# The silu product of q and k kept in its PSUM bank, in a language model tower

## The edit

The product is written back to the bank that it read; both splits read the bank; and whoever writes a bank next waits for the low half (`qk_lo`) instead of tanh and product. VectorE's wait for the high half of block j - 2 falls away. The tile `qk32` stays allocated and is used only while the kernel starts.

```diff
@@ TensorE, qk_proj
                 elif j >= 3:
-                    pe.wait_ge(th_ok, blocks(b, c0, j - 3))
-                    pe.wait_ge(qk32_ok, blocks(b, c0, j - 3))
+                    pe.wait_ge(qk_lo, blocks(b, c0, j - 3))
@@ TensorE, end of q_phase
-                pe.wait_ge(th_ok, blocks(b, c0, 5))
-                pe.wait_ge(qk32_ok, blocks(b, c0, 5))
+                pe.wait_ge(qk_lo, blocks(b, c0, 5))
@@ TensorE, tile_scores, before the token projection into mma
-                        pe.wait_ge(th_ok, blocks(b, c, 2 * H - 2))
-                        pe.wait_ge(qk32_ok, blocks(b, c, 2 * H - 2))
+                        pe.wait_ge(qk_lo, blocks(b, c, 2 * H - 2))
...
@@ ScalarE
             def qk_split(b, c0, j):
-                dst, src = (kT, qT)[j // H], qk32[:, j % 2, :]
+                dst, src = (kT, qT)[j // H], qk_bank(j)[:, :]
                 act.wait_ge(qk32_ok, blocks(b, c0, j))
@@ VectorE
             def silu(b, c0, j):
-                dst = qk32[:, j % 2, :]
+                dst = qk_bank(j)[:, :]
                 dve.wait_ge(th_ok, blocks(b, c0, j))
-                if j >= 2:
-                    dve.wait_ge(qk_hi, blocks(b, c0, j - 2))
                 V.scalar_tensor_tensor(dst, th[:, j % 2, :], 1.0, qk_bank(j)[:, :], ALU.add, ALU.mult).then_inc(qk32_ok, 1)
 
             def qk_split(b, c0, j):
-                dst, src = (kT, qT)[j // H], qk32[:, j % 2, :]
+                dst, src = (kT, qT)[j // H], qk_bank(j)[:, :]
```

More of the change, by code:

```diff
@@ L702, in a_phase @@
                     if t == 1:
-                        pe.wait_ge(th_ok, blocks(b, c0, 2 * H - 1))
-                        pe.wait_ge(qk32_ok, blocks(b, c0, 2 * H - 1))
+                        pe.wait_ge(qk_lo, blocks(b, c0, 2 * H - 1))
                     elif t == 2 or not nxt:
@@ L717, in a_phase @@
                         elif t == 2:
-                            pe.wait_ge(th_ok, blocks(b, c0, 2 * H - 2))
-                            pe.wait_ge(qk32_ok, blocks(b, c0, 2 * H - 2))
+                            pe.wait_ge(qk_lo, blocks(b, c0, 2 * H - 2))
                         else:
```

## What the kernel has to compute

```python
h = rms_norm(concat(unigram[x], ngram[hash2(x)], ngram[hash3(x)]) @ W_tok + b) * norm_w   # K = 1536
y = layernorm(h)
q, k = silu(y @ Wq), silu(y @ Wk)          # the stage that changes
v, ld = y @ Wv, log_sigmoid(y @ Wf)
o = lightning_attention_with_scalar_decay(q, k, v, ld)   # chunks, running state per head
h = h + rms_norm(o) * norm_attn @ Wo
h = h + ternary_ffn(quantise(layernorm(h)))
```

## Where the time went without the edit

| | before |
|---|---|
| median of 3 runs | 1761.35 us (1757.92 to 1761.95) |
| the profiled execution's own span | 1762.9 us |
| PE busy | 1525.1 us, 87% |
| DVE busy | 1307.6 us, 74% |
| POOL busy | 891.6 us, 51% |
| ACT busy | 760.5 us, 43% |
| chain that ended last | DVE 35%, PE 27%, issue 14%, ACT 11%, POOL 6%, DMA 5% |

### Its profile

How to read it: one execution, slowest core, us unless ns; L and a number is a source line. 1 busy time by engine, 2 the same in 40 slices (tenths; PEclk the granted TensorE clock), 3 DMA queues, 4 the chain that set the end, 5 groups by cost and what they waited for, 6 DMA issues and landing times.

```text
span 1762.9 us, 29017 instructions
## 1 busy us (share of the span) xinstructions
PE 1525.1 (87%) x9783; PEld 798.3 (45%) x9845; DVE 1307.6 (74%) x2158; ACT 760.5 (43%) x1550; POOL 891.6 (51%) x1088
## 2 busy tenths in 40 slices
PE   2788989899998999979888998989999899898965
PEld 1345444454544545444443544445454454544532
DVE  3678777687767868677786877869786787868764
ACT  2344443453534444343543544344453444434441
POOL 2427364373726637354562737447372664736352
PEclk9999999899999999999998999999999999999987
DMA  8826354353544636344462635536354463634311
GB/s 215 184 47 124 84 95 107 72 118 84 99 98 84 124 69 119 80 96 103 84 129 58 117 84 96 114 76 115 84 102 95 84 124 70 121 81 95 72 25 33
DMA packets 405638, 170.23 MB, mean 97 GB/s; under 512 B 380608, under 2 KB 380672, under 8 KB 405504
## 3 DMA queue, kind: packets, MB, share of 16 engines
q1 hardware_dynamic: 390088, 118.07, 35.8%
q0 software_dynamic: 15360, 50.34, 11.2%
q10 hardware_dynamic: 56, 0.00, 0.0%
HBM read 59.29 MB, written 16.78 MB: 43 GB/s over the span
## 4 chain that ended last, share of the span: by engine, by line
DVE 35%; PE 27%; issue 14%; ACT 11%; POOL 6%; DMA 5%; SPq 1%; DVEq 0%; POOLq 0%; ACTq 0%
DVE cs L939 6%; PE mma L225 4%; PE mma L227 4%; PE mma L226 4%; DMA catT<-cs 4%; DVE qk L981 4%; POOL cat L396 3%; PE mmb L225 3%; DVE qT L986 3%; PE mmb L227 2%; PE mmb L226 2%; DVE bst L949 2%; DVE kT L986 2%; DVE kd L1143 2%; DVE xn L1043 2%
## 5 line engine op out<-in xcount | busy, mean ns | idle before, releaser
L225 PE MATMUL mma<-wt,catT 128*128 128x512 f16 x768 | 307.2, 400 | 55.8 <-DMA catT<-cs 44.5
L226 PE MATMUL mma<-wt,catT 128*128 128x512 f16 x768 | 305.8, 398 | 0.0
L227 PE MATMUL mma<-wt,catT 128*128 128x512 f16 x768 | 304.8, 397 | 0.0
L441 POOL TENSOR_TENSOR lda<-before,ldp 128x1024 f16<-128x1024 f16 x64 | 140.7, 2228 | 287.0 <-DVE ldp L1005 287.0
L939 DVE SCALAR_TENSOR_TENSOR cs<-cat,cs 128x512 f16<-128x512 f32 x192 | 212.3, 1106 | 35.6 <-ACT cs L789 35.6
L396 POOL DMA_INDIRECT cat<-n_L_tok_ngram_table_dram,idx_now x128 | 135.6, 1060 | 34.2 <-issue 31.8
L225 PEld LDWEIGHTS mma<-wt,catT 128*128 128x128 f16 x768 | 78.2, 102 | 148.8 <-issue 47.1
L875 ACT ACTIVATE ointer<-oxb,ex 128x128 f32<-128x128 f32 x224 | 63.8, 367 | 145.9 <-PE sco L227 145.9
L227 PEld LDWEIGHTS mma<-wt,catT 128*128 128x128 f16 x768 | 78.3, 102 | 100.8 <-issue 17.9
L789 ACT ACTIVATE cs<-cat 128x512 f16<-128x512 f32 x192 | 116.0, 618 | 6.7 <-DMA cat<-n_L_tok_ngram_table_dram,idx_now 3.8
L226 PEld LDWEIGHTS mma<-wt,catT 128*128 128x128 f16 x768 | 78.3, 102 | 83.1 <-issue 14.2
(11 more groups left out here) (255 smaller groups left out, 4469.6 us busy)
## 6 DMA issues: line engine op xcount, KB each, us to landing
out_dram<-obuf SPq DMA_DIRECT2D x64, 256.0 KB, 2.1
catT<-cs SPq DMA_TRANSPOSE x192
ktok<-in_L_tok_W_dram SPq DMA_DIRECT2D x8, 256.0 KB, 6.0
cat<-n_L_tok_ngram_table_dram,idx_now POOLq DMA_INDIRECT x128, 4.3
ktok<-kT SPq DMA_TRANSPOSE x128, 2.5
vs<-in_L_tok_W_dram SPq DMA_DIRECT2D x4, 256.0 KB, 7.7
cat<-L_tok_unigram_table_dram,idx_now POOLq DMA_INDIRECT x64, 4.4
vs<-in_L_attn_Wv_dram SPq DMA_DIRECT2D x4, 256.0 KB, 6.6
```

The lines of the kernel that those rows point to most:

```text
L225: nc.tensor.matmul(mm, act_hi, w_hi_, start=first, stop=False)
L226: nc.tensor.matmul(mm, act_hi, w_lo_, start=False, stop=False)
L227: return nc.tensor.matmul(mm, act_lo, w_hi_, start=False, stop=last)
L441: pool.tensor_tensor(lda[:, t, :, :], before[:, :].unsqueeze(1).to_broadcast([P, 2 * H, P]), ldp[:, t, :, :].rearrange("p h g -> p (h g)") ...
```

## Timing with the edit

The edit saved 3.0% of the run time.

The changed kernel takes 1708.28 us (median of 4 runs, 1704.08 to 1715.59) where the kernel before takes 1761.65 us (4 runs, 1757.92 to 1764.74): ratio 0.9702, 95% interval [0.9671, 0.9733], so 53 us or 3.0% faster. The profiled executions spanned 1713.8 us after and 1762.9 us before.

The account below looks back on a forecast made before the run. VectorE was taken to set the pace in the q and k stage. Of 3.2 us per stage off TensorE's waits, about two thirds were carried, 2.2 us x 16 = 35 us, giving 1726 us, range 1706 to 1749 us.

Parts of the forecast that it names:

- VectorE sets the pace there: In the q and k stage, where the change acts, VectorE and not TensorE was said to set the pace.
- the low splits shrink to 0.69 us: VectorE's low splits, given a PSUM input, were expected to take 0.69 us everywhere: 3.4 us less VectorE time per stage.
- The cat splits: On VectorE, these splits were expected to keep two SBUF inputs and their wait; no size was given.
- the longer hold costs TensorE only some tenths: Banks held until the low half is done may stall TensorE some tenths of a us in a block or two per stage.
- The way to the other side: Hold stalls TensorE by half of 1.39 us in two blocks per stage, nothing won: about 22 us lost; slower chance 0.05.
- 3.2 us per stage go from TensorE's waits: Before decays 2.1 us of wait go, and most of the token projection's 1.13 us: 3.2 us per stage.
- only two thirds of it would be carried: Of 3.2 us per stage, about two thirds were carried into kernel time: 2.2 us x 16 = 35 us.
- the gathers that GpSimd starts after lda don't move: GpSimd's gathers after lda were said to stay in place, the reason for carrying about two thirds of 3.2 us.

## Review

### Why the prediction was right, and what it sized too small

**The main cause, shown.** In 15 of the 16 q and k stages two low splits on VectorE, which read two SBUF tiles, took 2.2 to 2.4 us instead of 0.69 us (in the last stage three took 1.0 to 1.2 us), because GpSimd was building lda (8.79 us in four instructions) at that time. Reading the product from PSUM makes them 0.68 to 0.69 us: 2 x 1.69 = 3.4 us less per stage, and the macro tile became 3.16 us shorter on average (104.4 to 101.2 us). The kernel went from 1761.65 to 1708.28 us, ratio 0.9702 [0.9671, 0.9733]. Six runs bear the cause out:

- with the product in PSUM only for the three blocks whose low splits meet lda, the ratio was 0.9681, the whole gain;
- with it there only for the two blocks that met lda before, 0.9778: a third low split slid into the time of lda and took 2.26 us;
- with it there for the six others, 1.0035, no gain;
- with lda cut to 8 of 128 columns, the kernel took 1698.0 us without the change and 1695.0 us with it, two runs that differ by less than each one's own spread: next to nothing is left to win;
- with TensorE's new waits alone, and the product in SBUF, 0.9988, no difference.

The Trainium skill, page "SBUF — State Buffer", section "Who interferes with whom", says that a VectorE instruction with two SBUF inputs contends with a GpSimd instruction that reads SBUF, and one with at most one such input, outside the two-port performance modes, does not. This case agrees: 2.38 us against 0.68 us for the same split beside lda, with the place of one input changed, and 0.69 us with both inputs in SBUF when lda is not being built.

**That VectorE sets the pace there, and that the low splits shrink to 0.69 us.** Right. The forecast was 128 x 0.40 = 52 us of VectorE time; the low splits fell by 52.1 us (from 140.1 to 88.0 us) and VectorE's whole busy time by 45.4 us. The cat splits (low halves of the gathered embedding rows, which have two SBUF inputs) kept their wait in part: in a stage, one takes 1.99 us inside lda after (1.93 us before), the other 1.18 us instead of 1.78 us. What is missing from the 52 us went in the main to instructions that now fall beside GpSimd's: the sum `ksum` went from 0.925 to 1.009 us on average, a small `ct` subtraction from 0.27 to 0.90 us.

**That the longer hold costs TensorE only some tenths.** Right in the changed kernel: 0.24 us at block 5. By itself, with slow splits ahead of it, the hold cost 1.66 and 1.84 us of stall in a stage, and still no time, as those waits only took the place of the later one. The way to the other side (22 us lost, by a longer hold with nothing won at the splits) did not come about; the nearest run to it, with the product in PSUM for the six blocks that did not meet lda, lost 6 us.

**That 3.2 us per stage go from TensorE's waits.** The number was close, 3.16 us measured, but it was read from the wrong waits, and that it fits is in part luck. The forecast took 2.1 us from the wait before the decays and 1.1 us, most of it, from the one before the token projection. The first wait went whole in the stage shown (2.62 us to none); the 33.1 us that the forecast named for the whole kernel were only five waits, the longest 7.1 us. The second wait did not go but grew, from 1.13 to 1.56 us, as the projection now waits for the low half of block 6. So TensorE's decays came 2.56 us earlier after the start of lda and its token projection 2.13 us earlier. Nor do these starts set the time: with TensorE's new waits alone the token projection came 1.28 us later than before, with only three blocks in PSUM 1.25 us earlier than in the changed kernel, and the time stayed what it was in each case (0.9988 of the kernel before; 0.9681 beside 0.9702). What came 3.43 us earlier is VectorE's own walk into the attention stage, from the last low split to `ksum`. As VectorE works in program order, all that it saves ahead of `ksum` starts that stage sooner.

**That only two thirds of it would be carried.** This is the term that was mis-sized. It rested on "the gathers that GpSimd starts after lda don't move". They do. In program order they stand behind GpSimd's part of kd and pT, which needs ScalarE's part, and that needs VectorE's. GpSimd's timeline, first before, then after:

```profile
864.45 1.52 POOL L462 TENSOR_TENSOR pT<-p,pT 128x512 f16<-128x512 f32 x1
866.14 1.32 POOL L396 DMA_INDIRECT cat<-L_tok_unigram_table_dram,idx_now  x1 [0.17 <-issue]
```

```profile
837.22 1.53 POOL L462 TENSOR_TENSOR pT<-p,pT 128x512 f16<-128x512 f32 x1
838.91 1.32 POOL L396 DMA_INDIRECT cat<-L_tok_unigram_table_dram,idx_now  x1 [0.17 <-issue]
```

The first gather came 21.01 us after the start of lda before and 17.58 us after: 3.43 us earlier, just as much as `ksum` in this stage. Over the 15 stages that have a next one, `ksum` came 3.26 us earlier on average, and 3.16 us of a macro tile stayed won: nearly all. The forecast's 3.2 us over 16 stages, with no third taken off, gives 51 us and 1710 us; measured were 53 us and 1708 us, inside the range of 1706 to 1749 us but near its lower end.

### What to carry to other kernels

Where one VectorE group has two durations (0.69 and 2.38 us here, hidden in a mean of 1.095 us), look at what GpSimd does in the long ones, and give such an instruction a PSUM input if the value comes from there anyway; only those that overlap need it, but count also those that slide into the overlap when others get shorter. Before taking off a part of a gain for work that "does not move", follow that work's own releaser one step back in program order. A wait that is added ahead of a longer wait for the same engine cost nothing here (0.9988 with the new waits alone), as it only took time from the later one; where the later waits grew as well, in the kernel with six blocks in PSUM, 0.35% was lost.

### What the runs showed that was not expected

- The wait goes both ways. Of the four pieces of lda three took 2.34 us and one 1.89 us before, and two and two after, so the four together 8.79 and 8.34 us: with fewer instructions of two SBUF inputs on VectorE beside it, GpSimd got faster too. In the last macro tile, which has no cat splits, all four took 1.89 us after. Line 441, first before, then after (ns, min/median/max):

```profile
L441 POOL TENSOR_TENSOR lda<-before,ldp x64: 1892/2336/2430, 112.3 to 1684.5; 128x1024 f16<-128x1024 f16 x64
```

```profile
L441 POOL TENSOR_TENSOR lda<-before,ldp x64: 1886/1893/2341, 111.2 to 1635.2; 128x1024 f16<-128x1024 f16 x64
```

And the last macro tile's four pieces, after (start, us):

```profile
1629.69 7.44 POOL L441 TENSOR_TENSOR lda<-before,ldp 128x1024 f16<-128x1024 f16 x4 [17.36 <-DVE ldp L998]
```

- A short VectorE instruction waits too: the subtraction of 128x16 elements took 0.18 us in the stage shown before, and 0.91 us in it after, when it came to lie beside the end of lda.
- Writing the product to PSUM cost nothing to speak of: 0.69 us for each, as before into SBUF.
- The granted clock of TensorE was 0.76 in the 7 us in which the stage before ends, in which it was busy 4.89 us, and 1.00 in the same 7 us after, busy 6.21 us. Windows of before, then after (PE, PEld, DVE, ACT, POOL busy, clock, DMA share, GB/s):

```profile
855.00:862.00 7.00, 4.89 (x20) 2.09 (x21) 5.50 (x11) 3.99 (x8) 1.17 (x1) 0.76 0.14 45
```

```profile
831.00:838.00 7.00, 6.21 (x43) 3.38 (x44) 6.30 (x9) 3.94 (x8) 3.10 (x3) 1.00 0.16 37
```

The mean over the span went from 0.956 to 0.971. The higher mean is no cause of the gain by itself: with TensorE's new waits alone the mean rose as far, to 0.970, and the time stayed the same. VectorE waited 7.3 us in all for TensorE's attention scores before and 1.3 us after; how much of the 53 us that made was not separated.
